# First weight matrix in three parts, matmuls on ones, pick matrices built on the chip, and bulk loads issued behind the first score rows, in a four-layer graph network

### What is the reference?

```python
def gat(x, adj, W, b, w_src, w_dst, H_w, H_b):          # x: (32, 256, 384)
    h = jnp.einsum('bnd,ade->bane', x, W)
    th = jnp.tanh(h)
    attn = einsum(th, w_src) + swapaxes(einsum(th, w_dst), 2, 3)
    attn = jnp.where(attn >= 0, attn, 0.2 * attn)
    attn = jnp.where(~adj[:, None], -999.0, attn)
    out = elu(heads_side_by_side(softmax(attn) @ h + b))
    gate = jax.nn.sigmoid(x @ H_w.T + H_b)
    return gate * out + (1.0 - gate) * x
...
x = _layernorm(x + gat(x, adj, L0...))
x = _layernorm(x + attention(x, adj, L1...))
x = _layernorm(x + gat(x, adj, L2...))
x = _layernorm(x + gat(x, adj, L3...))
```

### Which lines change?

The constants are loaded ahead of x. The first weight matrix comes in three transfers on ScalarE's queue, issued first, and is split third by third; the products of the first graph go by thirds as well. TensorE runs 8 matmuls on a tile of ones ahead of the first transposes and 6 behind them. The transposes and splits of the second graph move back, into and behind the gate product of the first. The pick matrices, before a load of 198 KB, are cast on GpSimd from 27 columns that are added to the constants, and GpSimd fills the second half of `pick`. The gate bias is loaded for the first layer alone, the rest later. The first of the two score rows of a graph is sent once its high part is there, the second as before. The later weights, masks and inputs are all issued by SyncE behind the first graph's score rows; some were issued by ScalarE before.

```diff
--- before.py
+++ after.py
@@ -112,10 +112,12 @@
-        consts = sb("consts", [P, P + KC * HEADS + HEADS])
+        consts = sb("consts", [P, P + KC * HEADS + HEADS + ROWS + 2 * HEADS])
         ident = consts[:, 0:P]
...
         part_of = consts[:, P + KC * HEADS:P + KC * HEADS + HEADS]
+        row_of = consts[:, P + KC * HEADS + HEADS:P + KC * HEADS + HEADS + ROWS]
+        sd_of = consts[:, P + KC * HEADS + HEADS + ROWS:P + KC * HEADS + HEADS + ROWS + 2 * HEADS]
         picks = sb("picks", [P, 2 * HEADS + ROWS * N], f16)
...
@@ -231,8 +233,12 @@
         const_ready = sem("const_ready")
-        picks_loaded = sem("picks_loaded")
-        pick_copied = sem("pick_copied")
+        picks_ready = sem("picks_ready")
+        pick_copied = [sem("pick_copied0"), sem("pick_copied1")]
+        ones_ready = sem("ones_ready")
+        first_w_loaded = [sem(f"first_w_loaded{k}") for k in range(KC)]
+        first_w_hi_ready = sem("first_w_hi_ready")
+        gate_rest_loaded = sem("gate_rest_loaded")
...
@@ -407,7 +413,7 @@
             if i < FIRST:
-                eng.wait_ge(first_w_lo_ready, i + 1)
+                eng.wait_ge(first_w_lo_ready, KC + i)
             else:
...
@@ -419,17 +425,33 @@
+        def load_first_weights(act):
+
+            for k in range(KC):
+                act.dma_start(w_stage[:, 0, k], weights_of(f"L0_gnn_{names[W]}")[:, k]).then_inc(first_w_loaded[k], 16)
+
+        def split_first_chunk_hi(act, k):
+
+            act.wait_ge(first_w_loaded[k], 16)
+            nc.scalar.activation(w_hi[:, 0, k], w_stage[:, 0, k], ACT.Copy, scale=WSCALE).then_inc(first_w_hi_ready, 1)
+
+        def split_first_chunk_lo(dve, k):
+
+            dve.wait_ge(first_w_hi_ready, k + 1)
+            nc.vector.scalar_tensor_tensor(w_lo[:, 0, k], w_stage[:, 0, k], WSCALE, w_hi[:, 0, k], op0=ALU.mult,
+                                           op1=ALU.subtract).then_inc(first_w_lo_ready, 1)
+
         def split_weights_hi(act, layer, which):
             i = order.index((layer, which))
-            act.wait_ge(w_loaded[i % STAGES], 16 * (i // STAGES + 1))
+            act.wait_ge(w_loaded[i % STAGES], 16 * (i // STAGES + (i % STAGES > 0)))
             nc.scalar.activation(w_hi[:, slot_of[layer, which]], w_stage[:, i % STAGES], ACT.Copy, scale=WSCALE)\
...
             i = order.index((layer, which))
-            dve.wait_ge(w_hi_ready, i + 1)
+            dve.wait_ge(w_hi_ready, i)
             nc.vector.scalar_tensor_tensor(w_lo[:, slot_of[layer, which]], w_stage[:, i % STAGES], WSCALE,
...
@@ -514,8 +536,13 @@
-            sp.wait_ge(parts_ready.sem, parts_ready.at(g))
             for i, row in enumerate((HEADS, 32 + HEADS)):
+                if i == 0:
+                    sp.wait_ge(sd_hi_ready.sem, sd_hi_ready.at(g))
+                    if g.layer > 0 or g.s >= 2:
+                        sp.wait_ge(w_ready.sem, w_ready.at(g.before()))
+                else:
+                    sp.wait_ge(parts_ready.sem, parts_ready.at(g))
                 sp.dma_start(pick[64 + i:65 + i, g.p, :, :],
...
@@ -554,24 +581,30 @@
             def _(sp):
+                sp.dma_start(consts[:, :], a["c_consts"]).then_inc(ident_loaded, 16)
                 load_x(sp, START)
-                sp.dma_start(consts[:, :], a["c_consts"]).then_inc(ident_loaded, 16)
-                load_weights(sp, 0, W)
-                load_x(sp, graph(0, 1))
                 sp.dma_start(row_pq[:, :], a["c_row_pq"]).then_inc(gat_rows_loaded, 16)
...
                 sp.dma_start(w_score[:, :, :, :], a["gat_score"]).then_inc(gat_rows_loaded, 16)
-                load_weights(sp, 0, H)
-                sp.dma_start(picks[:, :], a["c_picks"]).then_inc(picks_loaded, 16)
-                sp.dma_start(gate_bias[:, :, :], a["gate_b"].to_broadcast([P, len(GATS), C])).then_inc(small_loaded, 16)
                 sp.dma_start(pick_max[:, :, :], a["c_pick_max"]).then_inc(small_loaded, 16)
+                sp.dma_start(gate_bias[:, 0:1, :], a["gate_b"][:, 0:1, :].to_broadcast([P, 1, C])).then_inc(small_loaded, 16)
+                load_masks(sp, START)
                 sp.dma_start(row_in[:, :], a["att_rows"]).then_inc(att_rows_loaded, 16)
                 sp.dma_start(bv_col[:, :], a["att_bv"]).then_inc(att_rows_loaded, 16)
+                sp.wait_ge(pick_copied[0], 1)
+                flatten_d(sp, START)
                 load_weights(sp, ATT, WQ)
+                load_masks(sp, graph(0, 1))
+                load_x(sp, graph(0, 2))
                 load_weights(sp, ATT, WK)
-                sp.wait_ge(pick_copied, 2)
-                flatten_d(sp, START)
+                load_x(sp, graph(0, 3))
+                load_weights(sp, ATT, WV)
+                load_masks(sp, graph(0, 2))
+                load_weights(sp, ATT, WF)
+                load_masks(sp, graph(0, 3))
+                sp.wait_ge(pick_copied[1], 1)
                 flatten_d(sp, graph(0, 1))
+                sp.dma_start(gate_bias[:, 1:3, :], a["gate_b"][:, 1:3, :].to_broadcast([P, 2, C])).then_inc(gate_rest_loaded, 16)
                 flatten_d(sp, graph(0, 2))
...
@@ -598,6 +631,11 @@
                     transpose_tiles(x[:, g.s]).then_inc(xt_ready.sem, 1)
+
+                def warm(count):
+
+                    for _ in range(count):
+                        nc.tensor.matmul(ps_b[:, 0, 0:P], ones[:, :], ones[:, :], start=True, stop=True)
...
@@ -936,15 +974,21 @@
                     if g.layer == 0:
+                        pe.wait_ge(ones_ready, 1)
+                        warm(8)
                         pe.wait_ge(ident_loaded, 16)
                         transpose_x(g)
+                        warm(6)
                         pe.wait_ge(lo_ready.sem, lo_ready.at(g))
-                        transpose_x(g.next())
-                        values(g)
-                        pe.wait_ge(lo_ready.sem, lo_ready.at(g.next()))
+                        for k in range(KC):
+                            pe.wait_ge(first_w_lo_ready, k + 1)
+                            for t in range(NT):
+                                last = project_part(slot_of[g.layer, W], x_hi[:, g.p], x_lo[:, g.p], t, k, False)
+                                if k == KC - 1:
+                                    last.then_inc(h_ready.sem, 1)
                         transpose_th(g)
                         pe.wait_ge(const_ready, 2)
-                        pe.wait_ge(picks_loaded, 16)
+                        pe.wait_ge(picks_ready, 2)
                         pe.wait_ge(gat_rows_ready, len(GATS))
...
@@ -953,15 +997,20 @@
                         gate_part(g, 0, 2)
-                        for k in range(KC):
-                            gate_part(g, 1, k)
-                        pe.wait_ge(pick_copied, 2)
+                        gate_part(g, 1, 0)
+                        pe.wait_ge(gd_ready.sem, gd_ready.at(g))
+                        transpose_x(g.next())
+                        gate_part(g, 1, 1)
+                        gate_part(g, 1, 2)
+                        pe.wait_ge(pick_copied[0], 1)
                         broadcast_scores(g, 0)
                         broadcast_scores(g, 1)
+                        pe.wait_ge(lo_ready.sem, lo_ready.at(g.next()))
                         for k in range(KC):
...
                         broadcast_scores(g, 3)
+                        pe.wait_ge(pick_copied[1], 1)
                         for k in range(KC):
...
@@ -1143,8 +1192,10 @@
                     act.wait_ge(h_sb_ready.sem, h_sb_ready.at(g))
-                    if g.begins_layer() and g.layer == 0:
+                    if g.begins_layer():
                         act.wait_ge(small_loaded, 16 * 2)
+                        if g.layer > 0:
+                            act.wait_ge(gate_rest_loaded, 16)
                     row = gate_bias[:, GATS.index(g.layer), :].rearrange("p (o c) -> p o c", o=1).to_broadcast([P, NT, C])
...
@@ -1320,29 +1371,26 @@
                     if g.layer == 0:
-                        split_weights_hi(act, 0, W)
-                        load_masks(act, g)
+                        load_first_weights(act)
+                        load_weights(act, 0, H)
+                        load_x(act, g.next())
+                        split_first_chunk_hi(act, 0)
                         split_hi(g)
+                        split_first_chunk_hi(act, 1)
+                        split_first_chunk_hi(act, 2)
                         split_weights_hi(act, 0, H)
                         act.wait_ge(const_ready, 2)
-                        split_hi(g.next())
-                        load_x(act, graph(0, 2))
-                        load_masks(act, graph(0, 1))
-                        load_x(act, graph(0, 3))
                         tanh_h(g)
...
                         keep_sd_hi(g)
-                        load_masks(act, graph(0, 2))
                         exp_gd(g)
-                        load_masks(act, graph(0, 3))
+                        split_hi(g.next())
                         gate_tanh(g)
```

(29 more changed lines are left out.)

### What does the profiler show before the change?

How to read it: one execution, slowest core, us unless ns; L and a number is a source line. 1 busy time by engine, 2 the same in 40 slices (tenths; PEclk the granted TensorE clock), 3 DMA queues, 4 the chain that set the end, 5 groups by cost and what they waited for, 6 DMA issues and landing times.

```text
span 369.6 us, 8372 instructions; the slowest of 8 cores (363.7 to 369.6 us)
## 1 busy us (share of the span) xinstructions
PE 304.4 (82%) x3322; PEld 230.5 (62%) x3322; DVE 280.7 (76%) x583; ACT 205.2 (56%) x342; POOL 191.0 (52%) x189
## 2 busy tenths in 40 slices
PE   1667989897988889989995998998999989897620
PEld 1345777676766567776563666676776768685520
DVE  0744789987886688767863565799898989899894
ACT  2355586773527776866483465556555556564411
POOL 4228576787530750230304104577858494949673
PEclk9999999999998999999999799999999999998885
DMA  7934000030000000000002100000000000001102
GB/s 182 292 106 131 4 3 2 2 131 2 0 3 2 0 3 2 3 0 2 2 2 65 67 1 3 2 1 2 3 3 2 2 3 3 1 5 43 44 0 85
DMA packets 9814, 11.15 MB, mean 30 GB/s; under 512 B 3210, under 2 KB 9648, under 8 KB 9776
## 3 DMA queue, kind: packets, MB, share of 16 engines
q1 hardware_dynamic: 6256, 8.14, 7.1%
q10 hardware_dynamic: 3520, 2.49, 2.3%
HBM read 8.90 MB, written 1.57 MB: 28 GB/s over the span
## 4 chain that ended last, share of the span: by engine, by line
PE 45%; DVE 16%; ACT 6%; issue 6%; POOL 2%; DMA 1%; SPq 0%; POOLq 0%; ACTq 0%; DVEq 0%
PE ps_h L659 5%; PE ps_b L674 5%; PE ps_o L701 5%; PE ps_h L785 5%; PE ps_t L253 4%; DVE buf_a L1455 3%; PE ps_t L635 3%; PE ps_o L691 3%; PE ps_h L245 3%; PE ps_b L845 2%; PE ps_h L247 2%; PE ps_h L246 2%; DVE x_lo L1428 2%; DVE stats L261 2%; ACT x_hi L1122 1%
## 5 line engine op out<-in xcount | busy, mean ns | idle before, releaser
L1455 DVE SCALAR_TENSOR_TENSOR buf_a<-ps_b,maskT 128x512 f16<-128x512 f32 x144 | 94.7, 679 | 20.0 <-PE ps_b L674 14.6
L674 PE MATMUL ps_b<-s_parts,pick 128*128 128x256 f16 x288 | 56.1, 280 | 13.4 <-DVE buf_a L1455 7.5
L701 PE MATMUL ps_o<-buf_b,buf_a 128*128 128x66 f16 x1152 | 57.1, 195 | 2.8 <-DVE buf_a L1455 2.7
L701 PEld LDWEIGHTS ps_o<-buf_b,buf_a 128*128 128x128 f16 x1152 | 52.2, 99 | 8.7 <-DVE buf_a L1455 3.4
L674 PEld LDWEIGHTS ps_b<-s_parts,pick 128*128 128x128 f16 x288 | 24.6, 99 | 25.4 <-issue 16.0
L245 PE MATMUL ps_h<-w_hi,x_hi 128*128 128x384 f16 x96 | 32.6, 339 | 3.5 <-DVE x_lo L1428 2.9
L246 PE MATMUL ps_h<-w_lo,x_hi 128*128 128x384 f16 x96 | 32.3, 336 | 0.0
L247 PE MATMUL ps_h<-w_hi,x_lo 128*128 128x384 f16 x96 | 32.1, 335 | 0.0
L1840 POOL TENSOR_TENSOR buf_b<-buf_g,buf_b 128x792 f16<-128x792 f32 x12 | 25.4, 2119 | 11.0 <-ACT buf_b L1181 11.0
L459 POOL TENSOR_TENSOR w_lo<-w_stage,w_hi 128x1152 f16<-128x1152 f32 x8 | 19.7, 2473 | 20.4 <-ACT w_stage L451 20.4
L1127 ACT ACTIVATE th<-ps_h 128x768 f32<-128x768 f32 x12 | 9.7, 811 | 31.4 <-PE ps_h L247 31.4
(11 more groups left out here) (143 smaller groups left out, 812.3 us busy)
## 6 DMA issues: line engine op xcount, KB each, us to landing
w_stage<-in_L_gnn_W SPq DMA_DIRECT2D x3, 576.0 KB, 4.8
w_stage<-in_L_gnn_H_w SPq DMA_DIRECT2D x3, 576.0 KB, 5.6
out_x<-x SPq DMA_DIRECT2D x8, 192.0 KB, 1.9
x<-in_x SPq DMA_DIRECT2D x2, 384.0 KB, 5.6
x<-in_x ACTq DMA_DIRECT2D x2, 384.0 KB, 7.0
gate_bias<-in_gate_b SPq DMA_DIRECT2D x1, 576.0 KB
w_stage<-in_L_gnn_Wq SPq DMA_DIRECT2D x1, 576.0 KB, 10.2
w_stage<-in_L_gnn_Wk SPq DMA_DIRECT2D x1, 576.0 KB, 11.7
```

The costliest lines, as they stand in the source:

```text
L674: last = nc.tensor.matmul(ps_b[:, h % 2, m * N:(m + 1) * N], pick[:, g.p, h, m * P:(m + 1) * P], s_parts[:, g.p, :], start=True, stop=True)
L701: last = nc.tensor.matmul(sums[:, t, h % HALF].rearrange("p r e -> p (r e)"), w_att[:, h % NW, m, t * P:(t + 1) * P], vals[g.p][:, r, m, h ...
L1455: nc.vector.scalar_tensor_tensor(w_att[:, h % NW], ps_b[:, h % 2, :].rearrange("p (m n) -> p m n", m=NT), 0.0, maskT[:, g.s], op0=ALU.is_l ...
```

### How fast was the old version?

| | before |
|---|---|
| time, median of 3 runs | 369.37 us (368.32 to 371.09) |
| span of the profiled execution, slowest core | 369.6 us |
| spans of the 8 cores | 363.7 to 369.6 us |
| busy: PE, DVE, ACT, POOL | 82%, 76%, 56%, 52% |
| mean granted TensorE clock, die 0 and die 1 | 0.965, 0.971 |
| rate of the DMA, 4.7 to 20 us | 227 to 334 GB/s |

### What was predicted before the run?

Steps keep TensorE and VectorE busy behind a start-up where every engine waits; the gain was put there. 369.4 - 6.8 (5.6 up to h, 1.2 from score rows) + 0.4 for GpSimd = 363.0 us, range 360.0 to 366.4.

### Did it help?

Faster: a run takes 1.6% less time than it did.

| | before | after |
|---|---|---|
| time, median | 369.25 us (4 runs) | 363.88 us (4 runs) |
| ratio, 95% interval | | 0.9843 (0.9804 to 0.9882) |
| span of the profiled execution, slowest core | 369.6 us | 362.2 us |
| median span of the dies | 366.3 and 364.7 us | 360.5 and 360.6 us |

The kernel became 5.4 us faster. One of the four executions after the change took 391.5 us, in a slow state that both kernels show now and then; the ratio is of the others alone.

The account below looks back on a forecast made before the run.

Parts of the forecast that it names:

- the later steps hardly change: Graph steps after the start-up: they were to take nearly the same time, with no gain counted there.
- x perhaps 1 us later: Start-up: x arrives perhaps 1 us later than before, with the first product at 9.1 instead of 13.31 us.
- the faster rate comes within the products: First graph's products: extra matmuls bring the rate from 0.53 to 0.33 us within them; h ready at about 12.9 us.
- GpSimd charged with 0.4 us for being late: Start-up: GpSimd's pick-matrix casts take up to 12 us, ending near 22 when values need scaling from 20; 0.4 us charged.
- 1.2 us more from the score rows in the start-up: First broadcast: score rows sent earlier land 2 to 3 us after issue; gate products and transposes end last, about 22.1; 1.2 us gained.
- The strongest rival, later loads in the way: About 3.5 MB of loads from 18 us delay second graph's rows and third's x by 9 us; about 371; no separate chance.

### Why the total was right and its terms were not

The prediction put 6.8 us of gain into the start-up, took 0.4 us off for GpSimd, held that later steps hardly change, and arrived at 363.0 us. Measured were 363.88 us against 369.25. Direction and size hold, the account behind them does not. On the median core 1.5 us came from the start-up and 2.7 from a place that the prediction had dismissed; that these two errors nearly cancel is luck.

**The main cause of the 5.4 us is the passage from layer 1 to layer 2, where the score rows are now sent apart.** The first of a graph's two score rows is sent as soon as its high part exists instead of together with the second behind the split. In the kernel before with this alone, the time was 365.75 us against 369.26, 3.5 us less. In the trace its effect lies in one stretch: from the fifth tanh to the sixth the cores took 26.3 to 29.6 us before, and 25.15 with it. Two things make that up. The wait of TensorE for the rows fell from between 1.76 and 3.55 us to 0.65, and with it the distance from the split to the broadcast from at least 3.19 to 2.08 us. And behind the longer wait the granted clock was 0.50 (1.2 GHz) on six of eight cores, which stretched the work up to the next head sums from 5.93 to between 6.72 and 7.57 us; behind the short wait it stayed at 1.00 (2.4 GHz) on all of them. "TensorE: Matmul & The Clock Gate" of the Trainium skill, section Part 1: The HAM clock gate (the "warmup" mystery), tells of a clock that halves behind idleness; the granted clock here agrees on six cores (0.50, behind 1.78 us on one of them) and not on the two others, where it stayed at 1.00 behind 1.81 and 1.88 us.

**The 3.5 us are not all due to the order of the two rows.** With both rows put back behind the split in the changed kernel, the time was 364.77 us, 0.9 us more; all the rest of the change together is thus worth 4.5 us without it, and the two parts overlap at this passage. There the split was followed by the broadcast after 2.88 us, not 3.19 to 4.99: sending the rows apart saves 0.80 us of waiting. What was above 2.88 before went with a packet of instruction loading that lay in the rows' transfer on all eight cores and neither in the changed kernel nor in the one with the rows put back; with the rows sent apart alone it came behind them. No run tested that packet by itself. The clock fell on five cores with the rows put back, and the stretch took 25.9 to 27.5 us. The cores whose clock stayed up show the bare price of the wait: 25.9 against 25.15 us.

**Step "the later steps hardly change": failed.** It put these 2.7 us at nothing; on the median core they are the largest item.

**Step "x perhaps 1 us later": missed.** Its transposes began 3.45 us later (8.11 against 4.66, median of the cores), and this was the costliest miss in the start-up: the first product came at 11.8 instead of the forecast 9.1. The three parts of the first weight matrix, the gate's weights and the second graph's x went out on the other queue meanwhile. "DMA: Bandwidth & Descriptors" of the Trainium skill, section Queues, rings and completion order, says that both queues run on the same 16 DMA engines and that each of these takes turns between them. The trace agrees: with x moved to the head of the weights' queue, it was transposed from 5.57 on and the first product came at 9.24, as forecast for the change itself.

**Step "the faster rate comes within the products": right, and worth less than it seemed.** Without the matmuls on ones, 11 of the first 18 products ran at the slow rate instead of 4 (medians of the cores), and the way from the first product to tanh took 4.90 instead of 3.88 us; but the kernel took 364.08 us, no different within the scatter.

**Step "GpSimd charged with 0.4 us for being late": wrong mechanism.** The long cast took 2.74 us, not the 10 worked out from a shorter one of 1.25, and GpSimd was ready well before its next work. The shorter one was read on the slowest core; on the seven others it took 0.50 us. The price was paid by VectorE. Its preparation of the bias rows, 2.39 us before from the start of its first operation to the end of its last, took 5.55 (1.85 and 5.0 up to the start of the last), since the operation on two rows that ran beside the long cast stood still until the cast was done (2.74 us instead of 0.19 on one core). The bias product followed tanh by 2.36 instead of 1.63 us and the gate product by 5.25 instead of 4.35. With the casts moved to an idle time of GpSimd, these became 1.57 and 4.27. "SBUF — State Buffer" of the Trainium skill, section SBUF: two separate sides, describes a port pair of VectorE and GpSimd that one instruction holds for its whole length while the other engine is blocked; the trace agrees with it, down to the small operation that ends with the cast.

**Step "1.2 us more from the score rows in the start-up": failed.** The rows no longer hold the first broadcast, but that was worth little: the wait of 2.02 us that the prediction read stood on the slowest core, and on the other seven it was 0.48 to 0.65. The broadcast came 2.16 us earlier, the head sums only 1.47: they follow it by 6.57 us against 5.87, since TensorE now waits 0.56 us for ScalarE to read out the gate product, which before it had done while TensorE waited for the rows. With the rows sent apart alone the same 6.57 us came about, and the head sums began at 33.41 against 33.21, no earlier. In the changed kernel the split of the second graph's x, moved back, ends within 0.02 us of that reading; it is no more than a second bound of the same wait.

**The strongest rival, later loads in the way: did not happen.** From the second tanh to the third it took 17.47 us in both kernels.

The last 0.6 us of difference on the median core lie behind the twelfth tanh, where the granted clock of the cores falls at slightly different places in every execution. From there to the end it took 42.5 us before, 41.9 after, and 41.9 to 43.0 in the six other kernels; whether the change has a part in it stays open.

### What carries over to other kernels?

Look for an engine that waits for a small transfer in the middle of a pipeline, and send each part of it when that part is ready: there the wait is paid in full and, where TensorE's clock falls behind it, a second time. A queue of its own did not put x first here; issuing the weights behind it did. A wait read on one core should be looked up on the others before it is counted: here the slowest core's wait was three to four times that of the rest. Before work is moved to an idle GpSimd, see which VectorE operations run at that time, however small they are.

### What did the runs show of the hardware?

- At the passage from layer 1 to layer 2 a granted clock of 0.50 came behind 1.76 to 3.55 us of idle TensorE on six of eight cores before, and behind 1.44 us on five of eight with the rows put back together; behind 1.81 and 1.88 us it did not come on the two others, and never behind 0.65 us. Six transposes took 1.49 us at 0.50 against 0.82.
- A VectorE operation of 0.19 us took 2.74 beside a GpSimd cast, one of 0.56 us took 2.76.
- GpSimd cast 3072 columns from a broadcast source in 2.74 us. Another cast of 384 columns took 0.50 us on seven cores of the kernel before and 1.25 on the eighth, where VectorE's operation beside it took 1.74 us instead of 0.98.
- The transfer of two score rows at this passage let TensorE go on 2.05 to 2.06 us behind the issue of the second where no packet of instruction loading lay in it, and 2.37 to 4.17 us behind it where one did.
